# Spherical products of a graph layer computed in the loop of the layer before and kept in DRAM as float32

### What does this kernel compute?

```python
def layer0(feat, src, dst):                       # attention per channel
    f_src, f_dst, f_v = (feat @ W.T + b for W, b in ...)
    a = f_src[src] + f_dst[dst]
    e = where(a >= 0, a, 0.2 * a)
    sa = edge_softmax(e, dst)                     # over the edges of one destination
    return segment_sum(f_v[src] * sa, dst)

def layer1(h, edge_attr, edge_sh, src, dst):      # edge_attr [E, 32], edge_sh [E, 16]
    x_src = h[src]
    s = silu(silu(edge_attr @ fc1 + b1) @ fc2 + b2) @ fc3 + b3
    msg = silu(x_src @ W_node * s + edge_sh @ W_sh)
    a = silu(concat(x_src[:, :64], h[dst, :64], edge_attr) @ aW1 + ab1)
    a = silu(a @ aW2 + ab2) @ aW3 + ab3
    alpha = softmax(a, axis=0).mean(axis=1)       # over all edges
    out = h + segment_sum(msg * alpha, dst) @ W_out
    return layernorm(out)

h = relu(layernorm(x));  x = x + layer0(h, src, dst)
h = relu(layernorm(x));  return x + layer1(h, edge_attr_32, edge_attr_16, src, dst)
```

### Which lines change?

Layer 0's loop now loads the spherical attributes, makes the 8 matmuls of each item into a PSUM bank of its own, copies the bank to SBUF on ScalarE (`lay`) and stores it to a new DRAM tensor `sph_d` from ScalarE's queue (`keep`): 256 KB per item. The SBUF for this is taken out of `H`. The weights are split and placed at the start of layer 0 instead of layer 1. Layer 1's loop loads the item's 256 KB on SyncE's queue (`products`) in place of its two attribute loads, and VectorE adds from SBUF where it added from PSUM; the 8 matmuls are gone there. SyncE's `products` is called with item offset -4 and waits until an older item's buffer, one of four, is free.

```diff
--- before.py
+++ after.py
@@ -123,6 +123,7 @@
         ea_d = dram("ea_d", [3 * EA, EP], BF16)
         sh_d = dram("sh_d", [3 * SH, EP], BF16)
         msg_d = dram("msg_d", [NI, P, TJ * C], F32)
+        sph_d = dram("sph_d", [NI, P, TJ * C], F32)
 
 
...
@@ -722,10 +723,24 @@
                 oh_e = sb("l0_ohe", [P, 2, TJ, P], F32, st)
                 we_t = sb("l0_we", [P, 2, TJ, 2 * C], F32, st)
                 rest_of = sb("l0_rest_of", [P, R], F32, st)
+                spare = H[:, :, :].rearrange("p n c -> p (n c)")
+                sph_t = spare[:, 0:R * IT].rearrange("p (k e) -> p k e", e=IT)
+                sh_t = spare[0:4 * SH, R * IT:R * IT + U * IT // 2].bitcast(BF16).rearrange("p (k e) -> p k e", e=IT)
+                room = spare[:, R * IT + U * IT // 2:NBT * C]
+                w_sh_t = room[0:4 * SH, 0:C].bitcast(BF16).rearrange("p (k c) -> p k c", c=C)
+                small, small_rest = (room[0:SH, k * C:(k + 1) * C] for k in (1, 2))
+                small_cut = room[0:SH, 6 * C // 2:9 * C // 2].bitcast(BF16).rearrange("p (m c) -> p m c", c=C)
                 A = [ps(f"l0_A{k}", [P, IT], F32, st) for k in range(2)]
                 W = [ps(f"l0_W{k}", [P, TJ, C], F32, st) for k in range(2)]
                 OH = ps("l0_OH", [P, TJ, P], F32, st)
                 accp = [ps(f"l0_accp{k}", [P, IT], F32, st) for k in range(2)]
+                SPH = ps("l0_SPH", [P, TJ, C], F32, st)
+                s_small = sem("l0_small_loaded", st)
+                s_cut = sem("l0_small_cut", st)
+                s_placed = sem("l0_small_placed", st)
+                sph_ready = sem("l0_sph_ready", st)
+                sph_copied = sem("l0_sph_copied", st)
+                kept = [sem(f"l0_kept{k}", st) for k in range(R)]
                 idx_here = sem("l0_idx_here", st)
                 ld = [sem(f"l0_ld{k}", st) for k in range(U)]
...
@@ -761,9 +776,12 @@
                             if after(i, U):
                                 hold(sp, sp_passed,
                                      (a_ready, i - U + 1),
-                                     (top_ready, i - U + 1))
+                                     (top_ready, i - U + 1),
+                                     (sph_ready, i - U + 1))
                             sp.dma_start(lo_t[:, s, 0:IT], mark_d[bass.ds(off, IT)].partition_broadcast(P)).then_inc(ld[s], 16)
                             sp.dma_start(fd_t[:, s, :], dst_d[0][bass.ds(row, P), :]).then_inc(ld[s], 16)
+                            sp.dma_start(sh_t[0:3 * SH, s, :], sh_d[:, bass.ds(off, IT)]).then_inc(ld[s], 16)
+                            sp.dma_start(sh_t[3 * SH:4 * SH, s, :], sh_d[0:SH, bass.ds(off, IT)]).then_inc(ld[s], 16)
 
                         def step(lap, u):
...
@@ -792,6 +810,23 @@
 
                     @block.tensor
                     def _(pe):
+                        pe.wait_ge(s_cut, 5)
+                        pe.wait_ge(s_placed, 16 * 6)
+
+                        def attributes(lap, u, d):
+
+                            i, s, lp = item(lap, u, d)
+                            if not exists(i, NI):
+                                return
+                            sv = sh_t[:, s, :].rearrange("p (j e) -> p j e", j=TJ)
+                            pe.wait_ge(ld[s], 64 * (lp + 1))
+                            if after(i, 1):
+                                pe.wait_ge(sph_copied, i)
+                            for j in range(TJ):
+                                nc.tensor.matmul(SPH[:, j, :], sv[0:3 * SH, j, :], w_sh_t[0:3 * SH, 0, :], start=True, stop=False)
+                                last = nc.tensor.matmul(SPH[:, j, :], sv[:, j, :], w_sh_t[:, 1, :], start=False, stop=True)
+                            last.then_inc(sph_ready, 1)
+
                         def front(lap, u, d):
                             i, s, lp = item(lap, u, d)
...
@@ -856,17 +891,47 @@
 
                         def step(lap, u):
                             front(lap, u, 2)
+                            attributes(lap, u, 0)
                             turn(lap, u, 0)
                             collect(lap, u, -1)
                         run_items(pe, step)
 
                     @block.scalar
                     def _(act):
+                        act.dma_start(small, w_sh).then_inc(s_small, 16)
+                        act.wait_ge(s_cut, 5)
+                        for half, parts in enumerate(((0, 0, 0), (1, 1, None, 2))):
+                            for group, m in enumerate(parts):
+                                if m is not None:
+                                    act.dma_start(w_sh_t[group * SH:(group + 1) * SH, half, :],
+                                                  small_cut[:, m, :]).then_inc(s_placed, 16)
+
+                        def lay(lap, u, d):
+
+                            i, s, lp = item(lap, u, d)
+                            if not exists(i, NI):
+                                return
+                            g, gl = ring(s, lp)
+                            act.wait_ge(sph_ready, i + 1)
+                            if after(i, R):
+                                act.wait_ge(kept[g], 16 * gl)
+                            nc.scalar.activation(sph_t[:, g, :], SPH[:, :, :].rearrange("p j c -> p (j c)"),
+                                                 ACT.Copy).then_inc(sph_copied, 1)
+
+                        def keep(lap, u, d):
+                            i, s, lp = item(lap, u, d)
+                            if not exists(i, NI):
+                                return
+                            g, gl = ring(s, lp)
+                            act.wait_ge(sph_copied, i + 1)
+                            act.dma_start(sph_d[bass.ds(i, 1), :, :].rearrange("a p c -> (a p) c"),
+                                          sph_t[:, g, :]).then_inc(kept[g], 16)
+
                         def whose(lap, u, d):
                             i, s, lp = item(lap, u, d)
                             if not exists(i, NI):
                                 return
-                            act.wait_ge(ld[s], 32 * (lp + 1))
+                            act.wait_ge(ld[s], 64 * (lp + 1))
                             if after(i, 2):
                                 act.wait_ge(oht_ready, i - 1)
...
@@ -933,14 +998,27 @@
                             weights(lap, u, 0)
                             onehots(lap, u, 0)
                             link(lap, u, 1)
+                            lay(lap, u, 0)
                             whose(lap, u, 4)
+                            keep(lap, u, 0)
                         run_items(act, step)
+                        for k in range(R):
+                            act.wait_ge(kept[k], 16 * (NI // R))
 
                     @block.vector
                     def _(dve):
                         for t, v in ((acc0, 0.0), (qe_t[:, :, :, :], 0.0), (lo_t[:, :, IT:IT + 2], -FAR)):
                             nc.vector.memset(t, v).then_inc(zeroed, 1)
                         dve.wait_ge(zeroed, 3)
+                        nc.vector.memset(w_sh_t, 0.0).then_inc(s_cut, 1)
+                        dve.wait_ge(s_small, 16)
+                        nc.vector.tensor_copy(small_cut[:, 0, :], small).then_inc(s_cut, 1)
+                        dve.wait_ge(s_cut, 2)
+                        nc.vector.tensor_tensor(small_rest, small, small_cut[:, 0, :], ALU.subtract).then_inc(s_cut, 1)
+                        dve.wait_ge(s_cut, 3)
+                        nc.vector.tensor_copy(small_cut[:, 1, :], small_rest).then_inc(s_cut, 1)
+                        dve.wait_ge(s_cut, 4)
+                        nc.vector.tensor_tensor(small_cut[:, 2, :], small_rest, small_cut[:, 1, :], ALU.subtract).then_inc(s_cut, 1)
 
                         def onehot(lap, u, d):
...
@@ -1062,7 +1140,7 @@
                 lo_t = sb("l1_lo", [P, U, IT], BF16, st)
                 pd_t = sb("l1_pd", [P, U, 3 * C], BF16, st)
                 ea_t = sb("l1_ea", [4 * EA, U, IT], BF16, st)
-                sh_t = sb("l1_sh", [4 * SH, U, IT], BF16, st)
+                sph_t = sb("l1_sph", [P, R, IT], F32, st)
                 oht = sb("l1_oht", [P, R, IT], BF16, st)
                 h1_t = sb("l1_h1", [P, 2, IT], F32, st)
                 a1_t = sb("l1_a1", [P, 2, IT], F32, st)
...
                 s_placed = sem("l1_small_placed", st)
-                CUTS, PLACED, WEIGHTS = 3 + 3 * 4, 3 * 6, 4 + 5 + QUADS
+                CUTS, PLACED, WEIGHTS = 2 + 2 * 4, 2 * 6, 4 + 5 + QUADS
                 idx_here = sem("l1_idx_here", st)
                 ld = [sem(f"l1_ld{k}", st) for k in range(U)]
                 gat = [sem(f"l1_gat{k}", st) for k in range(U)]
                 store = [sem(f"l1_store{k}", st) for k in range(R)]
+                sph_here = [sem(f"l1_sph_here{k}", st) for k in range(R)]
                 oht_ready = sem("l1_oht_ready", st)
                 h1p = sem("l1_h1_product", st)
...
@@ -1143,7 +1219,7 @@
```

(65 more changed lines are left out.)

### What does the profiler show before the change?

The page is one execution under the profiler, slowest core; times in us unless marked ns, Lnnn a source line. Parts: engine busy times, 40 slices in busy tenths (PEclk is TensorE's granted clock), DMA queues, the critical chain, the costliest instruction groups (busy, mean ns, idle before and its releaser), DMA issues. The chain is left out here.

```text
span 3841.3 us, 77501 instructions
## 1 busy us (share of the span) xinstructions
PE 2989.5 (78%) x16868; PEld 1912.6 (50%) x16868; DVE 2723.9 (71%) x4515; ACT 2044.8 (53%) x4217; POOL 2100.4 (55%) x2148
## 2 busy tenths in 40 slices
PE   0146777777777777724799999999999999968883
PEld 0024555555555555512455555555555555547773
DVE  7859999999999999997344444444444444457777
ACT  3344555555555555512455555555555555558882
POOL 4327777777777777710566666666666666610000
PEclk9878999999999999967899999999999999989997
DMA  6775545455445544403667666677666766637772
GB/s 230 242 247 149 146 143 142 141 143 143 142 141 143 142 142 142 137 18 132 178 201 198 200 199 199 198 200 199 199 200 199 200 199 200 198 112 207 206 207 62
DMA packets 439033, 655.53 MB, mean 171 GB/s; under 512 B 79782, under 2 KB 293344, under 8 KB 438979
## 3 DMA queue, kind: packets, MB, share of 16 engines
q1 hardware_dynamic: 289922, 307.39, 28.2%
q0 software_dynamic: 98304, 268.57, 24.6%
q10 hardware_dynamic: 50752, 78.99, 5.8%
HBM read 530.01 MB, written 124.50 MB: 170 GB/s over the span
## 5 line engine op out<-in xcount | busy, mean ns | idle before, releaser
L1197 POOL DMA_INDIRECT l_G<-rows_d,l_sidx x1024 | 967.9, 945 | 597.6 <-ACT l_h L1336 292.6
L785 POOL DMA_INDIRECT l_G<-rows_d,l_sidx x1024 | 1014.2, 990 | 330.2 <-issue 304.6
L1336 ACT ACTIVATE l_h<-l_H,l_cols 128x512 f32<-128x512 f32 x512 | 351.8, 687 | 465.4 <-PE l_H L1243 367.7
L1428 DVE TENSOR_TENSOR l_msg<-l_G,l_ST 128x512 f32<-128x512 f32 x256 | 176.0, 687 | 507.3 <-issue 271.7
L853 PE MATMUL l_accp<-l_we,l_ohe 128*128 128x256 f32 x2048 | 495.2, 386 | 0.0
L809 PE MATMUL l_A<-ident,l_G 128*128 128x128 f32 x1024 | 172.8, 293 | 385.0 <-DVE l_oht L956 332.7
L853 PEld LDWEIGHTS l_accp<-l_we,l_ohe 128*128 128x128 f32 x2048 | 378.6, 195 | 42.5
L809 PEld LDWEIGHTS l_A<-ident,l_G 128*128 128x128 f32 x1024 | 112.6, 145 | 483.6 <-issue 242.9
L1416 DVE TENSOR_SCALAR big<-l_SC,l_cols 128x512 f32<-128x512 f32 x256 | 192.1, 751 | 219.6 <-PE l_SC L1258 219.6
L1577 PE MATMUL ag_accp<-ag_msg,ag_pick 128*128 128x128 f32 x2048 | 287.7, 288 | 68.0 <-ACT ag_msg L1561 33.7
L976 DVE TENSOR_TENSOR_SCAN l_qe<-l_lo,l_qe 128x512 f32<-128x512 bf16 x256 | 325.8, 1273 | 0.3
(11 more groups left out here) (197 smaller groups left out, 6033.0 us busy)
## 6 DMA issues: line engine op xcount, KB each, us to landing
msg_d<-l_msg ACTq DMA_DIRECT2D x256, 256.0 KB, 2.7
ag_msg<-msg_d SPq DMA_DIRECT2D x256, 256.0 KB, 3.0
l_G<-rows_d,l_sidx POOLq DMA_INDIRECT x2048, 3.3
l_lo<-mark_d SPq DMA_DIRECT2D x256, 128.0 KB
l_lo<-code_d SPq DMA_DIRECT2D x256, 128.0 KB
l_fd<-dst_d SPq DMA_DIRECT2D x256, 96.0 KB
l_pd<-dst_d SPq DMA_DIRECT2D x256, 96.0 KB
l_ea<-ea_d SPq DMA_DIRECT2D x256, 96.0 KB
```

Of the source, the lines that this page charges most:

```text
L785: nc.gpsimd.indirect_dma_start(out=G[:, s, j, :], out_offset=None, in_=rows_d[0][:, :], in_offset=bass.IndirectOffsetOnAxis(ap=sidx[:, hal ...
L1197: nc.gpsimd.indirect_dma_start(out=G[:, s, j, :], out_offset=None, in_=rows_d[1][:, :], in_offset=bass.IndirectOffsetOnAxis(ap=sidx[:, hal ...
L1336: nc.scalar.activation(out_t[:, s % 2, :], in_p[:, :], ACT.Silu, bias=cols[:, col:col + 1]).then_inc(ready, 1)
```

### What were the times without the change?

| | before |
|---|---|
| median of 3 runs | 3843.63 us (3841.02 to 3844.37) |
| the profiled execution's own time | 3843.13 us |
| span of its profile | 3841.3 us |
| TensorE matmuls busy | 2989.5 us (78%) |
| VectorE busy | 2723.9 us (71%) |
| GpSimd busy | 2100.4 us (55%) |
| ScalarE busy | 2044.8 us (53%) |
| DMA | 655.53 MB, mean 171 GB/s |

### What was expected?

TensorE was taken to bound layer 1's loop and GpSimd's gathers layer 0's. 3844 - 143 (matmuls) + 12 (layer 0 delay, stores) + 3 - 3 (set-up moved) + 5 (DMA traffic) gave about 3718 us, range 3695 to 3770.

### What happened to the run time?

Change in run time: -3.7%.

| | before | after |
|---|---|---|
| median | 3844.0 us, 8 runs (3841.02 to 3851.08) | 3701.0 us, 8 runs (3697.27 to 3714.18) |
| ratio | | 0.9634, 95% interval 0.9619 to 0.9648 |
| span of the profiled execution (its own time) | 3841.3 us (3843.13) | 3708.6 us (3710.46) |
| DMA | 655.53 MB, mean 171 GB/s | 789.79 MB, mean 213 GB/s |

What follows compares the result with a forecast made beforehand.

Steps and rivals of the forecast that it cites:

- TensorE's stream was the bound there: Layer 1's loop: TensorE busy all 800 us of the window at full clock, setting about 6.1 us an item.
- layer 0 had room for the same work: Layer 0's loop: GpSimd's gathers set about 5.3 us an item; TensorE waits 1.36 us before its transposes, room for 0.56.
- The saving: Layer 1's loop: removing the 8 spherical matmuls gives back 0.56 us an item, about 143 us over 256 items.
- The price in layer 1: Layer 1's loop: added DMA traffic raises the share from 0.70 towards 0.85, still hidden, at about 5 us.
- the set-up: Weights' set-up moves between layers: perhaps 3 us added where not hidden, and about as much given back.
- the layer's 15 us: Layer 0: 12 us for delay reaching VectorE's product and the stores, plus perhaps 3 us for the weights' set-up.
- Both terms of layer 1: Layer 1's loop: 143 us saved by removing the matmuls, and about 5 us paid for added DMA traffic.
- the small rest: The weights' set-up leaving layer 1 gives back about 3 us.
- the matmuls' own term: Layer 1's loop: the 8 matmuls leaving TensorE's stream save 0.56 us an item, about 143 us.
- The strongest way to the other side: Layer 0's chain lengthens by 0.56 us an item, traffic delays layer 1's gathers: about 3850 us; slower by over 0.2%: 0.04.

### Why was the prediction right, and which terms were off?

**The main cause.** The kernel is 143 us faster because the 8 small bfloat16 matmuls of each item left TensorE's stream in layer 1's loop, where TensorE was busy for 800 of 800 us and set the pace. With those matmuls (and the waits for them) alone left out of the kernel before, and all else kept, layer 1's loop fell from 1546.8 to 1375.1 us and the time from 3843.1 to 3675.5 us. That TensorE's stream was the bound there, and that layer 0 had room for the same work, was forecast, and both held: layer 0's half put alone into the kernel before costs 18.5 us, not the 140 us or more that the matmuls cost in layer 1.

**The saving was sized too small.** The prediction took 0.56 us an item, the time from the group's first weight load to the next group's, 143 us in all. A step of the loop became 0.72 us shorter (5.69 to 4.97 us), and with the matmuls alone left out the loop gave back 171.7 us, 0.67 us an item. What was left out lies at both edges of the group. Ahead of it, 0.09 us: its first weight load started 0.31 us after the 512-column matmul before it, where the next matmul now follows after 0.22 us. Behind it, 0.06 us: the transposes' first weight load had stood open behind a 128-column matmul and now starts together with a 512-column matmul and is over before it, and the transposes take 0.43 instead of 0.49 us. The Trainium skill, page "TensorE: Matmul & The Clock Gate", section "Step-by-step: what each phase is for", says that the engine pulls weight loads ahead of matmuls under way, so that the next tile's weights load while this one's matmul runs. This case's trace agrees for the changed kernel, where the transposes' load starts at 2603.17 us with the matmul before it. In the kernel before, the group's own first load was not pulled ahead like that, though a 512-column matmul was under way; why is not shown.

**The price in layer 1 was sized too small too, and named wrongly.** The prediction gave the added DMA traffic 5 us. The change's loop takes 1396.0 us where the matmuls' removal alone leaves 1375.1, so 21 us are given back. TensorE stood idle for 23 us of the changed kernel's loop, for 9 us with the matmuls alone left out and for 1 us in the kernel before; most of this idle time ends with a gather's rows or with VectorE's one-hot rows, which mark each edge's destination. The loop runs closer to GpSimd's limit: in a window of 800 us its waits for ScalarE to free a buffer fell from some 145 to some 45 us, so a slower gather now shows more. A gather took 979 to 981 ns on the mean instead of 945. It is not the traffic that lengthens them: with the 256 KB load left out a gather still took 972 ns. With the load kept and only VectorE's second operand moved from SBUF to PSUM, a gather took 946 ns, the loop 1377.4 us instead of the 1392.4 us of the changed kernel beside it, and the time was 3696.9 instead of 3706.9 us. So the change's own way of adding, from an SBUF buffer instead of a PSUM bank, returns about 10 to 15 us of the gain. The load has a share too: without it the loop took 1379.6 us in its profile, with its gathers still at 972 ns, so long gathers alone do not make the loop long. In time it was 4 us below the changed kernel's median of 3701.0 us and 10 below the 3707.0 us of its second measurement, about the scatter between the two. The two savings don't add, since either one alone brings the loop close to the 1375 us of the kernel without the matmuls; how the 21 us divide is not settled.

**Layer 0.** Forecast were 12 us for the loop, from delay that comes through to VectorE and from the stores, and 3 us for the set-up. Layer 0's last product came 22.7 us later in the changed kernel and 18.6 us later with layer 0's half put alone into the kernel before. The set-up did hold TensorE up: VectorE's split ends at about 303.3 us, ScalarE's queue then issues six small copies over 3.8 us, and the first matmul starts at 310.3 us where it had started at 304.2. But this cost nothing that the profiles show, because GpSimd, which sets the loop, never waited for it. What cost the time are the gathers, to which the prediction gave no new work and no longer time: one took 1013 ns on the mean (1009 with layer 0's half alone) instead of 990, 23.4 us (19.2) over all 1024, with the same 330 us of gaps between them. Over all eight profiles of this case the last product comes 647 to 650 us later than the gathers' summed time, whatever the start. So the step that was under-sized is the layer's 15 us, and what was missed in it is that GpSimd's gathers get longer without any new work. 105 of the 1024 took over 1.05 us before and 196 after, while VectorE had the same work; why is not shown. Without the store the gathers took 1003 ns, and the time did not move (3700.8 us). Between the loops 6 us came back, forecast as 3, since layer 1 places six pieces fewer.

**The sum.** Forecast: 3844 - 143 + 12 + 3 - 3 + 5 = 3718. From the profiles: -172 in layer 1's loop for the matmuls, +21 given back there, +23 up to layer 0's last product, -6 between the loops and +1 at the end make -133 for the profiled execution; the medians differ by 143, as that execution was one of the longer ones of its kernel. Both terms of layer 1 erred, by 29 and by 16 us, to opposite sides, layer 0 by 8 to the side of the 16, and the small rest by 2 us. That the terms come together so near to the profiled execution, 7 us above it, is luck: the mechanism was right, but only the matmuls' own term was within a quarter of what it measured, and the others made up for it. The other 10 of the 17 us are the distance from that execution to the median.

**The strongest way to the other side** was that layer 0 pays the full 0.56 us an item and the traffic delays layer 1's gathers, for 3850 us. Layer 0 paid 0.07 to 0.09 us an item (18.6 to 22.7 us over 256), and while layer 1's gathers did get longer, that cost 10 to 15 us, and it was not the traffic.

### What carries over to other kernels?

Where one loop is bound by one engine and a loop before it has room on that engine, work that depends on neither can move for the price of a round trip to DRAM: here 256 KB each way an item, for 0.67 us of TensorE time an item, of which about five sixths were kept (143 of 172 us). Size a removed group of matmuls from the step's length with and without it, that is from the last long matmul ahead of the group to the first behind it, not from the group alone: here the weight loads at both edges of a row of short matmuls added 0.15 to its 0.57 us. When a VectorE operand moves from PSUM to SBUF, look at the GpSimd instructions that run beside it: here gathers went from 946 to 980 ns. And where GpSimd's gathers set a loop, check their mean after any change to that loop, even one that gives GpSimd nothing to do: here 23 ns each were 23 us in layer 0, while a start of TensorE 6 us later cost nothing.

### What did the runs show of the hardware that was not expected?

An indirect DMA issued on GpSimd took 0.94 to 0.97 us as a rule in layer 1's loop. Of the 156 that started while VectorE ran a 128x512 f32 addition of two SBUF operands (first profile of the changed kernel), 126 took over 1.05 us, mostly 1.12 to 1.27 us, and none of the others did; the longest took 1.43 us. With one operand in PSUM 222 started during the addition, and the longest of all 1024 was 0.973 us. VectorE's addition itself took 692 ns from two SBUF operands and 686 from one.

The Trainium skill, page "SBUF — State Buffer", section "Who interferes with whom", says that a VectorE instruction with two SBUF inputs contends with a GpSimd instruction that reads SBUF, and infers that such an addition does not hold up the making of descriptors, as that needs the write side. The first sentence fits this case, since these gathers take their row numbers from a tile in SBUF; the inference does not fit it as far as these indirect gathers go: with the addition running most of them took 1.12 to 1.27 us, and 1.43 at the longest, in place of 0.95. Which part of the gather waits is not shown.

DMA traffic did not lengthen the issue of the gathers: 946 ns at a share of 0.86 and 260 GB/s with the PSUM operand, 945 at 0.70 and 199 GB/s in the kernel before.
